# Two attentions: float32 maxima turned twice, their float16 parts formed after the turn

**Profile.** How to read it: one execution, slowest core, us unless ns; L and a number is a source line. 1 busy time by engine, 2 the same in 40 slices (tenths; PEclk the granted TensorE clock), 3 DMA queues, 4 the chain that set the end, 5 groups by cost and what they waited for, 6 DMA issues and landing times. The chain is left out here.

```text
span 1289.2 us, 27743 instructions
## 1 busy us (share of the span) xinstructions
PE 996.6 (77%) x8908; PEld 653.8 (51%) x8908; DVE 822.7 (64%) x1770; ACT 694.5 (54%) x1325; POOL 581.3 (45%) x793
## 2 busy tenths in 40 slices
PE   3789654989858988888854552499997888888886
PEld 2456432777744544444423341388886444444443
DVE  2565241767649999999925775133323888889982
ACT  1355343868605877777743552122222477767775
POOL 3467546101022565665550657111111466666665
PEclk9899676999986999999995665699999699999999
DMA  4321032668751222222202443466663111111111
GB/s 134 106 57 41 26 111 84 173 193 233 224 160 55 73 71 72 74 75 65 57 18 66 123 114 105 141 196 184 192 187 109 41 49 44 47 49 48 48 44 30
DMA packets 151735, 126.30 MB, mean 98 GB/s; under 512 B 23760, under 2 KB 134272, under 8 KB 151648
## 3 DMA queue, kind: packets, MB, share of 16 engines
q1 hardware_dynamic: 141904, 107.05, 28.9%
q0 software_dynamic: 8016, 17.71, 4.7%
q10 hardware_dynamic: 1728, 0.46, 0.2%
HBM read 77.83 MB, written 44.70 MB: 95 GB/s over the span
## 5 line engine op out<-in xcount | busy, mean ns | idle before, releaser
L2089 ACT ACTIVATE attend_probs<-attend_attend_ps 128x512 f32<-128x512 f32 x640 | 353.8, 600 | 176.6 <-PE attend_attend_ps L2163 161.4
L2163 PE MATMUL attend_attend_ps<-attend_q,attend_ks 50*128 50x512 f16 (+3 forms) x1024 | 237.8, 307 | 30.4 <-ACT attend_probs L2089 28.1
L2052 POOL TENSOR_SCALAR_AFFINE_SELECT attend_probs<-attend_probs 128x512 f32<-128x512 f32 x256 | 159.7, 638 | 175.9 <-ACT attend_probs L2089 171.5
L2131 PE MATMUL attend_attend_ps<-attend_ks,attend_q 48*128 48x128 f16 (+3 forms) x1024 | 190.5, 317 | 25.6 <-DMA attend_ks<-k_stack 16.4
L2176 PE MATMUL attend_attend_ps<-attend_probs,attend_vals 128*32 128x512 f32 (+3 forms) x2048 | 178.8, 446 | 0.0
L2258 DVE TENSOR_REDUCE attend_neg_max<-attend_attend_ps 128x2 f32<-128x1024 f32 x128 | 155.0, 1211 | 10.2 <-PE attend_attend_ps L2143 10.2
L2143 PE MATMUL attend_attend_ps<-identb,stairs 64*128 64x128 bf16 (+1 forms) x1280 | 143.5, 214 | 0.0
L2163 PEld LDWEIGHTS attend_attend_ps<-attend_q,attend_ks 50*128 50x128 f16 x1024 | 70.0, 94 | 128.3 <-ACT attend_probs L2089 100.2
L2260 DVE TENSOR_REDUCE attend_neg_max<-attend_attend_ps 128x2 f32<-128x768 f32 x128 | 121.9, 952 | 19.6 <-PE attend_attend_ps L2143 18.6
L2143 PEld LDWEIGHTS attend_attend_ps<-identb,stairs 64*128 64x128 bf16 x1280 | 105.7, 100 | 17.9 <-issue 4.8
L1800 DVE TENSOR_TENSOR experts_hidden<-experts_experts_ps,experts_gate 128x512 f32<-128x512 f32 x39 | 27.0, 692 | 136.8 <-ACT experts_gate L1779 136.8
(11 more groups left out here) (319 smaller groups left out, 1964.4 us busy)
## 6 DMA issues: line engine op xcount, KB each, us to landing
experts_w_in<-in_L_ffn_w_dram SPq DMA_DIRECT2D x78, 176.0 KB, 2.4
q_stack<-middle_parts SPq DMA_DIRECT2D x24, 256.0 KB, 3.3
k_stack<-middle_parts SPq DMA_DIRECT2D x24, 256.0 KB, 3.6
attend_q<-q_stack SPq DMA_DIRECT2D x64, 96.0 KB
attend_ks<-k_stack SPq DMA_DIRECT2D x64, 96.0 KB
middle_w_in<-in_L_ffn_W_dram SPq DMA_DIRECT2D x23, 256.0 KB
middle_w_out<-in_L_ffn_W_dram SPq DMA_DIRECT2D x23, 256.0 KB
experts_rows<-sorted POOLq DMA_DIRECT2D x39, 128.0 KB, 2.5
```

Of the source, the lines that this page charges most:

```text
L2052: pool.affine_select(out=block_, in_=block_, compare_op=ALU.is_ge, fill=0.0, base=0, pattern=[[0, GH], [1, P]], channel_multiplier=-1).the ...
L2089: act.activation(probs[:, u.par, 2 * c + side, :], ps[:, PROB + side, :], ACT.Exp, scale=SCALE ** -2)\
L2131: pe.matmul(ps[:, bank + side, col:col + (qt + 1) * P], q[rows(side, KR), g, pair, qt * P:(qt + 1) * P], ks[rows(side, KR), g, pair, 0:(qt ...
L2163: mm = pe.matmul(ps[:, PROB + side, col:col + S - kt * P], ks[rows(side, KM), g, pair, kt * P:(kt + 1) * P], q[rows(side, KM), g, pair, kt ...
```

**Timings so far.**

| what | value |
|---|---|
| median of 3 runs | 1289.96 us (1285.94 to 1295.38) |
| profiled execution, its own time | 1290.72 us |
| span of the profile | 1289.2 us |
| PE, DVE, ACT, POOL busy | 996.6, 822.7, 694.5, 581.3 us |
| stretch 1045 to 1275 us (second attention): PE, DVE, ACT, POOL busy of 230 us | 200.4, 194.8, 165.2, 154.2 us |
| mean granted TensorE clock over the run | 0.893 |

**Task.**

```python
q = q.reshape(b, s, NH, HD).transpose(0, 2, 1, 3)      # b=8, s=512, NH=16, HD=8
...
scores = jnp.einsum('bhqd,bhkd->bhqk', q, k) / jnp.sqrt(jnp.float32(HD))
scores = jnp.where(causal, -jnp.inf, scores)
attn = jax.nn.softmax(scores, axis=-1)
ctx = jnp.einsum('bhqk,bhkd->bhqd', attn, v)
```

**Modification.** The maxima stay in float32 and are turned by two float32 matmuls side by side, into partitions 0 to 31 and 32 to 63 of the bank. `neg_max` is widened to 32 columns, of which 16 are zeros, so that the second copy begins at partition 32. ScalarE writes both copies, scaled, as float16 to `maxT`; VectorE then overwrites the second copy with the scaled float32 value of the bank minus that float16 value. This last instruction stands behind the third reduction of the step, where the copy before stood behind the second. The high and the low rows now lie apart, so four transfers of 8 rows each take the place of two of 16. The float16 identity is dropped in the setup. The diff, without the renumbered waits of the setup:

```diff
-            pool.tensor_copy(k.identh[:, :], k.ident[:, :]).then_inc(base_set.sem, 1)
...
-        neg_max = sb("neg_max", [P, 2, 2, HP, QT])
-        max_parts = sb("max_parts", [P, 2, 2, 2, HP * QT], F16)
-        maxT = sb("maxT", [2 * GH * QT, 2, P], F16)
+        neg_max = sb("neg_max", [P, 2, 2 * GH * QT])
+
+        LOW = 2 * GH * QT
+        maxT = sb("maxT", [2 * LOW, 2, P], F16)
...
                     u = t - 3
                     sp.wait_ge(maxT_ready.sem, maxT_ready.done(u))
-                    for side in range(2):
-                        sp.dma_start(q[64 * side + KR:64 * side + KM, u.group, :, :], maxT[16 * side:16 * side + 16, u.par, :])\
-                          .then_inc(max_in[u.par].sem, 16)
+                    for part in range(2):
+                        for side in range(2):
+                            row, first = 64 * side + KR + part, LOW * part + HP * QT * side
+                            sp.dma_start(q[row:row + 1, u.group, :, :], maxT[first:first + HP * QT, u.par, :])\
+                              .then_inc(max_in[u.par].sem, 16)
...
+            def high_maxima(u):
+                act.wait_ge(max_turned.sem, max_turned.done(u))
+                if u.past(2):
+                    act.wait_ge(max_in[u.par].sem, u.pair * 64)
+                act.activation(maxT[:, u.par, :], ps[0:2 * LOW, TURN, 0:P], ACT.Identity, scale=SHIFT).then_inc(high_done.sem, 1)
...
+                    if c == 1 and active(t, 1, UNITS):
+                        high_maxima(t - 1)
...
             def turn_maxima(u):
-                pe.wait_ge(parts_done.sem, parts_done.done(u))
-                pe.matmul(ps[0:2 * GH * QT, TURN, 0:P], max_parts[:, u.par, :, :, :].rearrange("p s a b -> p (s a b)"),
-                          k.identh[:, :], start=True, stop=True)\
-                  .then_inc(max_turned.sem, 1)
+
+                pe.wait_ge(maxed.sem, maxed.done(u))
+                for part in range(2):
+                    mm = pe.matmul(ps[LOW * part:LOW * (part + 1), TURN, 0:P], neg_max[:, u.par, :], k.ident[:, :], start=True, stop=True)
+                mm.then_inc(max_turned.sem, 1)
...
-                    pe.wait_ge(max_in[u.par].sem, (u.pair + 1) * 32)
+                    pe.wait_ge(max_in[u.par].sem, (u.pair + 1) * 64)
...
+            dve.memset(neg_max[:, :, GH * QT:], 0.0)
+
             def reduce(u, c):
 
                 dve.wait_ge(scored.sem, scored.after(u, 2 * c + 1))
+                if c == 0 and u.past(2):
+                    dve.wait_ge(max_turned.sem, max_turned.done(u - 2))
                 first = max_pair(u, c)
                 pair_banks = ps[:, first:first + 2, :]
-                out = neg_max[:, u.par, :, :, :]
+                out = neg_max[:, u.par, 0:GH * QT].rearrange("p (s h j) -> p s h j", s=2, h=HP)
...
-            def split_maxima(u):
...
-                dve.tensor_scalar(parts[:, :, 0, :], flat, SHIFT, None, ALU.mult).then_inc(high_done.sem, 1)
+            def low_maxima(u):
                 dve.wait_ge(high_done.sem, high_done.done(u))
-                dve.scalar_tensor_tensor(out=parts[:, :, 1, :], in0=flat, scalar=SHIFT, in1=parts[:, :, 0, :],
-                                         op0=ALU.mult, op1=ALU.subtract).then_inc(parts_done.sem, 1)
-
-            def copy_maxima(u):
-                dve.wait_ge(max_turned.sem, max_turned.done(u))
-                if u.past(2):
-                    dve.wait_ge(max_in[u.par].sem, u.pair * 32)
-                dve.tensor_copy(maxT[:, u.par, :], ps[0:2 * GH * QT, TURN, 0:P])\
-                   .then_inc(maxT_ready.sem, 1)
+                low = maxT[LOW:2 * LOW, u.par, :]
+                dve.scalar_tensor_tensor(out=low, in0=ps[LOW:2 * LOW, TURN, 0:P], scalar=SHIFT, in1=low,
+                                         op0=ALU.mult, op1=ALU.subtract).then_inc(maxT_ready.sem, 1)
...
-                if active(t, 1, UNITS):
-                    split_maxima(t - 1)
                 for c in range(MCH):
...
-                    if c == 1 and active(t, 1, UNITS):
-                        copy_maxima(t - 1)
+                    if c == 2 and active(t, 1, UNITS):
+                        low_maxima(t - 1)
```

More of the change, by code:

```diff
@@ L278, in _ @@
             pool.tensor_copy(k.identb[:, :], k.ident[:, :]).then_inc(ident_ready.sem, 1)
-            pool.wait_ge(base_set.sem, 11)
+            pool.wait_ge(base_set.sem, 10)
             pool.affine_select(out=k.stairs[:, :], in_=k.stairs[:, :], compare_op=ALU.is_ge, fill=NEG, base=-P // 2,
@@ L290, in _ @@
                                pattern=[[-HD, NH], [0, HD]], channel_multiplier=1).then_inc(base_set.sem, 1)
-            pool.wait_ge(base_set.sem, 15)
+            pool.wait_ge(base_set.sem, 14)
             pool.affine_select(out=head, in_=head, compare_op=ALU.is_ge, fill=0.0, base=HD - 1,
@@ L295, in _ @@
             for n, m in enumerate(range(-(B - 1), B)):
-                pool.wait_ge(base_set.sem, 16 + n)
+                pool.wait_ge(base_set.sem, 15 + n)
                 pool.affine_select(out=k.batch_mask[:, :], in_=k.batch_mask[:, :], compare_op=ALU.not_equal,
@@ L302, in _ @@
                 .then_inc(base_set.sem, 1)
+            pool.wait_ge(base_set.sem, 31)
+            pool.tensor_copy(k.counted[:, :], k.counted_i[:, :]).then_inc(base_set.sem, 1)
             pool.wait_ge(base_set.sem, 32)
-            pool.tensor_copy(k.counted[:, :], k.counted_i[:, :]).then_inc(base_set.sem, 1)
-            pool.wait_ge(base_set.sem, 33)
             pool.wait_ge(norms_ready.sem, 1)
@@ L1899, in attend @@
         scored, maxed = signal("scored", 2 * MCH), signal("maxed", MCH)
-        high_done, parts_done = signal("high_done"), signal("parts_done")
-        max_turned, maxT_ready = signal("max_turned"), signal("maxT_ready")
-        max_in = [signal(f"max_in{i}", 2, 16) for i in range(2)]
+        max_turned, high_done, maxT_ready = signal("max_turned"), signal("high_done"), signal("maxT_ready")
+        max_in = [signal(f"max_in{i}", 4, 16) for i in range(2)]
         prob_ps, exped, masked = signal("prob_ps", 2 * SCH), signal("exped", 2 * SCH), signal("masked", QT)
@@ L2262, in reduce @@
                 ins.then_inc(maxed.sem, 1)
-            def split_maxima(u):
-                flat = neg_max[:, u.par, :, :, :].rearrange("p s h j -> p s (h j)")
-                parts = max_parts[:, u.par, :, :, :]
-                if u.past(2):
-                    dve.wait_ge(max_turned.sem, max_turned.done(u - 2))
-                dve.wait_ge(maxed.sem, maxed.done(u))
-                dve.tensor_scalar(parts[:, :, 0, :], flat, SHIFT, None, ALU.mult).then_inc(high_done.sem, 1)
-                dve.wait_ge(high_done.sem, high_done.done(u))
-                dve.scalar_tensor_tensor(out=parts[:, :, 1, :], in0=flat, scalar=SHIFT, in1=parts[:, :, 0, :],
-                                         op0=ALU.mult, op1=ALU.subtract).then_inc(parts_done.sem, 1)
-            def copy_maxima(u):
-                dve.wait_ge(max_turned.sem, max_turned.done(u))
-                if u.past(2):
-                    dve.wait_ge(max_in[u.par].sem, u.pair * 32)
-                dve.tensor_copy(maxT[:, u.par, :], ps[0:2 * GH * QT, TURN, 0:P])\
-                   .then_inc(maxT_ready.sem, 1)
+            def low_maxima(u):
+                dve.wait_ge(high_done.sem, high_done.done(u))
+                low = maxT[LOW:2 * LOW, u.par, :]
+                dve.scalar_tensor_tensor(out=low, in0=ps[LOW:2 * LOW, TURN, 0:P], scalar=SHIFT, in1=low,
+                                         op0=ALU.mult, op1=ALU.subtract).then_inc(maxT_ready.sem, 1)
             def divide(u):
@@ L2367, in program @@
         k.ident, k.identb = sb("ident", [P, P]), sb("identb", [P, P], BF16)
-        k.identh, k.stairs = sb("identh", [P, P], F16), sb("stairs", [P, 2 * P], BF16)
+        k.stairs = sb("stairs", [P, 2 * P], BF16)
         k.batch_mask = sb("batch_mask", [P, P], BF16)
```

**Estimate beforehand.** VectorE's order and waits set today's step; after the change, an 8.75 us transfer loop, 0.95 us more. Counted fully in 48 units and half in 16, 46 plus 8 less a little gives 48 us: 1338 us, 8 in 10 between 1290 and 1370.

**Effect.** New time over old: 1.143, so slower.

The changed kernel takes 1477.59 us (median of 10 runs, 1469.91 to 1485.11) against 1291.12 us for the kernel before in the same comparison (10 runs): a ratio of 1.143, 95% interval 1.140 to 1.147. That is 186 us slower, where 48 us were forecast. The profiled execution has a span of 1474.4 us and a mean granted clock of 0.835, where it was 0.893.

A forecast was written before the change was run, and what follows sets the result against it.

The forecast's parts named there:

- the right side: Whole kernel: slower than before, chance 0.75, against same 0.12 and faster 0.13.
- the ring through the transfers: Attend1: low parts, four transfers and TensorE's next scores become a loop of 8.75 us, 0.95 us more than now.
- the slack that the kernel had: Attend1 before the change: maxima arrive at 1142.4, TensorE wants them at 1143.01, so 0.6 us to spare.
- VectorE is relieved: VectorE in attend1: two split instructions, a copy and idle time go, one combining instruction comes; 0.5 to 0.6 us saved a unit.
- ScalarE's instruction: ScalarE in attend1: a new instruction of some 0.3 us falls into a gap of about 1 us behind the turn.
- The terms of the loop: Attend1 unit: 4.4 to low parts, 2.6 issues, 0.76 last move, 0.3 signal, 0.7 first scores; 8.75 us.
- The 0.3 us for the signal: Transfers of the maxima: some 0.3 us from the last move until the signal reaches TensorE.
- the 4 KB: Transfers of the maxima before the change: two transfers, the last of their 4 KB moving at about 1142.1.
- The row ends: The 16 units that end a row: loop's extra time counted half, since other waits already stand there; 8 us in all.
- The 48 units inside rows: Units inside rows of the batch: the loop's extra 0.95 us counted in full, 46 us in all.
- The float32 turn: TensorE in attend1: turning the maxima in float32 costs about 0.2 us more.
- The other side's case: Transfer issues: half the rows cost half, loop 7.5 us, VectorE saves 0.3 us in 64 units, 1271 us; faster 0.13.

The follow-up runs named there:

- the filled kernel: Changed kernel with 10 needless matmuls on TensorE per unit, between the bank wait and the wait for the transferred maxima: 1446.78 us against 1295.06 us, ratio 1.118.

**Why the prediction was wrong.**

The prediction had the right side and the ring through the transfers, but not what this ring does to TensorE's clock, and so a quarter of the size: 1338 us, 48 more than before, where 1477.59 us came out, 186 more.

**The main cause.** The change makes a ring of the way of the maxima: low parts, transfers, TensorE's next scores, three reductions, next low parts. That ring is longer than the unit it has to fit in, so TensorE stands idle about 2.5 us in most units; behind such gaps its granted clock falls to 0.50, in 42 stretches and 198 us together, and TensorE's slow work lengthens the same ring. The kernel before with only four transfers in place of two and the copy one reduction later, without any float32 turn, takes 1441.54 us, 150 of the 186 us more. Each of the two alone costs 33.5 and 24.2 us: apart they go only a little beyond the slack that the kernel had, together they go far beyond it and set off the clock in most units. With two transfers in place of the four, and nothing else changed in the changed kernel, the time falls to 1327.05 us.

**VectorE is relieved, as predicted, to no use.** It was to save 0.5 to 0.6 us a unit, about 0.3 of it in busy time, net of a combining instruction of about 0.3 us. Its busy time fell from 822.7 to 798.3 us, 0.38 us a unit, and the new instruction takes 0.28 us. But 192.1 us of idle time now stand ahead of its first and third reductions, where 10.2 us stood. ScalarE's instruction takes 0.27 us where 0.3 was said.

**The terms of the loop held at the upper clock.** The prediction summed 4.4 us to the low parts, 2.6 of issues, 0.76 and 0.3 to the landing and the signal, and 0.7 for TensorE's first scores: 8.75 us. With TensorE kept at work by ten needless matmuls in the gap, one unit of the trace shows 4.64, 2.71, 1.15 and 0.72, with 0.03 between: 9.25 us. So this sum was 0.5 us short, half of it in the way to the low parts. The 0.3 us for the signal was an estimate that no run shows by itself: in the changed kernel's unit above the last of the transferred bytes moves at 1283.6 us, 0.7 us behind the issues, and the scores begin 0.46 us behind it. The two or four transfers carry 8 KB a unit, not the 4 KB that the prediction read; no term of the sum rests on this.

**The step that failed** was to take these durations, all read at the upper clock, for a ring that makes TensorE idle. In the most frequent unit of the changed kernel the first scores still take 0.73 us, but the way from the first reduction to the low parts takes 6.3 us instead of 4.4. In a slower unit they take 1.20 and 7.2 us, since the matmuls between ran at about half the rate (eight mix matmuls in 1.93 us for 1.06). The most frequent unit came to 11.0 us where 8.75 was predicted, and to 9.25 when the clock was held. In one unit the granted clock was 0.96 in the gap and 0.50 for 6.4 us behind it, so the idle stretch costs a second time, in the work behind it.

**The row ends were to cost half** of the others, 8 us in all, and this term missed by most. The units in which a row ends take 13.8 and 13.0 us in the two attentions, where they took 7.8 and 10.1: 71 us over 16 rows. The 48 units inside rows, for which 46 us were summed, cost 87 us. At a row's end TensorE also has to wait for the low parts before it may turn the context in the same bank (22.5 us and 12.6 us of waits in all, at weight loads and matmuls, where it was 8.8). With the needless matmuls in the gap the row ends took 10.8 us in both attentions, so most of their cost hangs on the clock as well.

**One cost was not seen at all.** The float32 turn gives TensorE six more instructions a unit, counted in the prediction as 0.2 us of its time; at the clock of 1.00 the turn takes 0.39 us (the filled kernel, 1288.02 us) where it took 0.22. They also lengthen its loop body, and 81 instruction blocks are moved instead of 44, nine of them in the second round of each loop, where the kernel before moves none: the body seems to be fetched anew in each round. At two units of each attention, eight units apart, TensorE stands still for up to 4.1 us (14.8 us in the four cases). The kernel before with the old turn done four times, which has the same number of TensorE instructions as the changed one, also moves 81 blocks and takes 27.7 us more, 19 us of it in these four units. With the 150 us of four transfers and the late copy that makes 178 of the 186 us. The last 8 us were not traced further, and whether the two parts just add was not tested.

**The other side's case**, an issue with half the rows at half the cost and 1271 us in all, is refuted: an issue with 8 rows took 0.635 us in the median, one with 16 rows 0.618 us. The DMA engines were nearly idle (a DMA share of 0.02 in the gap of the changed kernel), and still the split alone made the kernel before 33.5 us slower: four issues took 2.7 us where two took 1.3.

**What to carry to other kernels.**

Before moving work off the busiest engine, follow the data that comes back to the start of the next step and write its way down as a ring; where the ring is longer than the step, the engine that was relieved gains nothing. If the ring opens a regular gap on TensorE (2.5 us in a unit of 11 here), price it again with TensorE at the lower clock (0.50 here, eight mix matmuls in 1.93 us for 1.06), and do not add up the costs of two delays that share one slack. Join small transfers on such a ring (two for four took 150 us off here), and look at the count of instruction blocks (44 and 81 here) after any change that lengthens an unrolled loop body.

**What the hardware showed that was not expected.**

- The price of issuing a small transfer within SBUF hardly depended on its rows: 0.618 us with 16 rows (the kernel before), 0.635 us with 8 (the changed kernel), and 0.505 us with 16 rows that go to two partitions 64 apart (two transfers in the changed kernel), all medians.
- A gap of 2.5 us on TensorE was followed by 6.4 us at a granted clock of 0.50 with the engine busy all through, and such gaps in most units by 42 stretches at 0.50, 198 us together. Ten needless matmuls in the gap kept it at 1.00 in most units and made the kernel 31 us faster.
- Three more matmuls and three weight loads in each of eight unrolled units moved the instruction queue from 44 to 81 blocks and cost 27.7 us, of which two units of each attention, eight units apart, showed 3 to 6 us each. That it is TensorE's instructions that are fetched anew is inferred, from its waits at the returns to the start of its loop (3.81, 3.91, 2.67 and 3.26 us) and from the edit, which touched no other engine.
